# The last attention item of a local layer: key rotation on VectorE, and another order of TensorE's products

## What was changed

- The rotated keys of the layer's last item are added on VectorE, behind their cosine product; GpSimd leaves that add out.
- TensorE's `last_step`: both halves of the scores come before the first half of the output product; the transposes of the normalised rows come behind those of the first probabilities; the second half of the output product moves up to there; the first W1 chunk goes behind the first value product and the second probabilities' transposes, the second chunk behind the second value product.
- VectorE normalises behind the first lowering of scores, and splits the normalised rows behind the second.
- ScalarE scales and copies the normalised rows around the second exponentials instead of before the first.

```diff
@@ rotate_tile (GpSimd)
-                        if seq or adds_first_keys:
+                        if seq != vector_adds:
                             add_rotated(1, seq, this)
-                rotate_tile(0, layer_tiles, adds_first_keys=False)
-                for t in range(1, TILES):
+                rotate_tile(0, layer_tiles, vector_adds=0)
+                for t in range(1, TILES - 1):
                     rotate_tile(t, layer_tiles + t)
+                rotate_tile(TILES - 1, layer_tiles + TILES - 1, vector_adds=SEQS - 1)
@@ step (VectorE)
                     if not following:
                         statistics(layer_tiles, layer_tiles + 1)
-                        normalise(layer_tiles, layer_tiles + 1)
...
                     lower_scores(item, 0, last)
+                    if not following:
+                        normalise(layer_tiles, layer_tiles + 1)
...
+                    lower_scores(item, 1, last)
                     if not following:
                         split_xnT(layer_tiles + 1, first_xnT)
-                    lower_scores(item, 1, last)
                     if following:
                         times_sin(1, following, item)
                         sum_squares(1, following)
                         times_cos(1, following, item)
+                    if following and not second:
+                        add_keys(following)
@@ step (ScalarE)
                         act.activation(w1_hi_cols[:, :], fw[:, 0:W1_COLS], ACT.Copy).then_inc(w1_hi_done, 1)
-                        scaled_xnT(first_xn_bank, layer_tiles, layer_tiles + 1, first_xnT)
-                        leading_xnT(layer_tiles, layer_tiles + 1, first_xnT)
...
                     copy_probsT(item, 0, last)
+                    if not following:
+                        scaled_xnT(first_xn_bank, layer_tiles, layer_tiles + 1, first_xnT)
                     exponentials(item, 1)
+                    if not following:
+                        leading_xnT(layer_tiles, layer_tiles + 1, first_xnT)
                     copy_probsT(item, 1, last)
@@ last_step (TensorE)
                     turn_k(item)
+                    pe.wait_ge(kT_copied[seq], this)
                     pe.wait_ge(oT_split[previous.seq], previous.this)
+                    for half in range(2):
+                        scores(item, half, whole=True)
                     pe.wait_ge(attn_added[seq], item.before)
                     pe.wait_ge(wo_lo_done, layer + 1)
                     output(previous, 0, 2)
-                    pe.wait_ge(kT_copied[seq], this)
-                    scores(item, 0, whole=True)
-                    turn_xn(first_xn_bank, tile)
-                    scores(item, 1, whole=True)
                     pe.wait_ge(probs_ready[0][seq], this)
                     turn(1, probs[:, 0]..., probsT_ready[0][seq])
-                    pe.wait_ge(xnT_split, tile)
-                    pe.wait_ge(w1_lo_done, pieces[0])
-                    hidden_chunk(0, chunks_before)
+                    turn_xn(first_xn_bank, tile)
+                    output(previous, 1, 2)
                     pe.wait_ge(v_mixed[seq], item.before * DMA)
                     pe.wait_ge(probsT_copied[0][seq], this)
                     values(item, 0).then_inc(o_ready[0][seq], 1)
                     pe.wait_ge(probs_ready[1][seq], this)
                     turn(2, probs[:, 1]..., probsT_ready[1][seq])
-                    hidden_chunk(1, chunks_before)
+                    pe.wait_ge(xnT_split, tile)
+                    pe.wait_ge(w1_lo_done, pieces[0])
+                    hidden_chunk(0, chunks_before)
                     pe.wait_ge(probsT_copied[1][seq], this)
                     values(item, 1).then_inc(o_ready[1][seq], 1)
-                    output(previous, 1, 2)
+                    hidden_chunk(1, chunks_before)
```

More of the change, by code:

```diff
@@ L1335, in run_layer, with rotate_tile @@
                 layer_tiles = (layer * TILES + 1)
-                def rotate_tile(t, before, adds_first_keys=True):
+                def rotate_tile(t, before, vector_adds=None):
                     this = (before + 1)
@@ L1436, in times_cos, with add_keys @@
                     .then_inc(cos_done[i][item.seq], 1)
-            def add_first_keys(item):
+            def add_keys(item):
                 dve.wait_ge(cos_done[1][item.seq], item.this)
@@ L1549, in start @@
                     times_cos(1, first, None, pairs[2])
-                    add_first_keys(first)
+                    add_keys(first)
                 def step(previous, item, following, second):
```

## What the kernel has to compute

```python
def local_attention(q, k, v):            # windows of 64 see themselves and the window before
    sim = jnp.einsum('bhwie,bhwje->bhwij', bq, bk2) * QK_SCALE
    sim = jnp.where(mask, -jnp.finfo(sim.dtype).max, sim)
    attn = jax.nn.softmax(sim, -1)
    out = jnp.einsum('bhwij,bhwje->bhwie', attn, bv2)
def attn_layer(x, Wqkv, qs, ksc, Wo):
    q, k, v = jnp.split(x @ Wqkv, 3, -1)
    q = l2norm(q) * qs
    k = l2norm(k) * ksc
    q = q * cos * scale + rotate_half(q) * sin * scale
    k = k * cos * inv + rotate_half(k) * sin * inv
    return local_attention(q, k, v) ... @ Wo
def ffn_layer(x, g, bln, W1, b1, W2, b2):
    xn = (x - mu) / jnp.sqrt(var + 1e-05) * g + bln
    a, gate = jnp.split(xn @ W1 + b1, 2, -1)
    return a * jax.nn.gelu(gate, approximate=False) @ W2 + b2
for i in range(DEPTH):
    x = attn_layer(shift_tokens(x), ...) + x
    x = ffn_layer(shift_tokens(x), ...) + x
```

## Baseline

| | before |
|---|---|
| time, median of 3 runs | 3172.2 us (3171.68 to 3172.33) |
| the profiled execution: time, span | 3171.47 us, 3169.7 us |
| busy: PE / DVE / ACT / POOL | 2992.1 / 2204.6 / 1726.9 / 1309.4 us |
| granted TensorE clock, mean | 0.988 |

### Profiler output for the unedited kernel

One profiled execution on the slowest core, in us unless ns is written; L12 is line 12 of the kernel. 1 busy time (PEld: TensorE's weight loads), 2 busy tenths in 40 slices (PEclk: granted clock), 3 DMA queues, 4 the chain that ended last, 5 costly groups with the idle time before them and its releaser, 6 DMA issues.

```text
span 3169.7 us, 76747 instructions
## 1 busy us (share of the span) xinstructions
PE 2992.1 (94%) x31034; PEld 2616.3 (83%) x31034; DVE 2204.6 (70%) x3496; ACT 1726.9 (54%) x2719; POOL 1309.4 (41%) x1665
## 2 busy tenths in 40 slices
PE   7867969999999999999999999999999999999999
PEld 6646858888988888988888988879888889888889
DVE  6685757776577776677775677775677765777765
ACT  4565545555555555555555555555555555555554
POOL 1022344544344544254443344453345443445440
PEclk9998989999999999999999999999999999999999
DMA  3100010001110002110002200012100011100011
GB/s 136 41 1 6 17 52 21 20 19 53 56 49 20 19 22 61 46 50 20 19 20 75 61 21 20 19 41 61 55 21 19 20 53 55 49 20 19 22 35 51
DMA packets 84410, 115.80 MB, mean 37 GB/s; under 512 B 12876, under 2 KB 70746, under 8 KB 80730
## 3 DMA queue, kind: packets, MB, share of 16 engines
q1 hardware_dynamic: 71130, 67.98, 7.1%
q10 hardware_dynamic: 12928, 42.91, 5.3%
HBM read 55.93 MB, written 4.19 MB: 19 GB/s over the span
## 4 chain that ended last, share of the span: by engine, by line
PE 56%; DVE 16%; issue 6%; ACT 4%; POOL 3%; SPq 1%; DMA 1%; DVEq 0%; ACTq 0%; POOLq 0%
PE pair L1905 11%; DVE top L1461 7%; PE pair L2010 4%; PE pair L2012 4%; PE pair L2011 4%; DVE probs L1464 3%; DVE sums L1450 3%; PE pair L1962 3%; ACT probs L1719 3%; PE pair L1889 3%; PE pair L1891 3%; PE pair L1890 3%; PE pair L1946 3%; PE small L1911 3%; PE small L1913 3%
## 5 line engine op out<-in xcount | busy, mean ns | idle before, releaser
L1308 POOL TENSOR_TENSOR rot<-rot,sin_part 128x1024 f32<-128x1024 f32 x186 | 443.3, 2383 | 445.1 <-DVE rot L1435 445.1
L1719 ACT ACTIVATE probs<-probs 128x1024 f32<-128x1024 f32 x192 | 203.3, 1059 | 320.2 <-DVE probs L1464 320.2
L1315 POOL TENSOR_TENSOR rot<-rot,inverse 128x1024 f32<-128x1024 f32 x192 | 365.9, 1906 | 21.3 <-POOL rot L1308 0.4
L2010 PE MATMUL pair<-x_hi,w_hi 128*114 128x256 f32 (+1 forms) x1152 | 330.4, 287 | 4.7 <-DVE x_lo L1584 4.7
L2012 PE MATMUL pair<-x_hi,w_lo 128*114 128x256 f32 (+1 forms) x1152 | 324.9, 282 | 0.0
L2011 PE MATMUL pair<-x_lo,w_hi 128*114 128x256 f32 (+1 forms) x1152 | 323.9, 281 | 0.0
L1889 PE MATMUL pair<-wqkv_hi,x_hi 128*128 128x512 f32 x720 | 300.2, 417 | 2.4 <-DVE x_lo L1491 2.4
L1891 PE MATMUL pair<-wqkv_hi,x_lo 128*128 128x512 f32 x720 | 283.5, 394 | 0.0
L1890 PE MATMUL pair<-wqkv_lo,x_hi 128*128 128x512 f32 x720 | 281.6, 391 | 0.0
L1670 ACT ACTIVATE work<-pair 128x1024 f32<-128x1024 f32 x186 | 189.3, 1018 | 166.2 <-PE pair L1891 165.9
L1461 DVE TENSOR_REDUCE top<-pair 128x8 f32<-128x1024 f32 x192 | 234.1, 1219 | 54.6 <-PE pair L1947 54.6
(11 more groups left out here) (264 smaller groups left out, 9079.6 us busy)
## 6 DMA issues: line engine op xcount, KB each, us to landing
V<-V ACTq DMA_DIRECT2D x96, 260.0 KB, 2.9
probs<-in_attn_w SPq DMA_DIRECT2D x30, 512.0 KB, 3.5
fw<-in_ffn_w ACTq DMA_DIRECT2D x6, 2140.0 KB, 9.2
xs<-stream SPq DMA_DIRECT2D x192, 64.0 KB
xs<-stream SPq DMA_DIRECT2D x192, 63.5 KB
attn_rest<-in_attn_w SPq DMA_DIRECT2D x6, 1152.0 KB, 5.3
layer_tables<-in_rope SPq DMA_DIRECT2D x6, 1024.0 KB, 5.8
bit_raw<-in_bit_w SPq DMA_DIRECT2D x3, 1024.0 KB, 6.9
```

The costliest lines, as they stand in the source:

```text
L1308: pool.tensor_tensor(rot[i][:], rot[i][:], sin_part[i][:], ALU.add).then_inc(rotated[i][seq], 1)
L1315: pool.tensor_tensor(rot[i][:], rot[i][:], inv.to_broadcast([P, HEADS, HD]), ALU.mult)\
L2010: mm(out, w1_hi[:, c, at:at + n], x_hi[:, c, :, :], start=(c == 0), stop=False)
```

## Forecast, written ahead of the run

In each layer's last item TensorE waits on GpSimd's keys, then the softmax chain of VectorE, ScalarE and its own transposes. Gaining 0.3 to 2.0 us per layer, likeliest 1.3, six layers give 8 us: 3164.5 us, range 3156 to 3176.

## On the chip

Slower: a run takes 1.1% more time than it did.

The changed kernel takes 3206.57 us (median of 4, 3203.08 to 3208.05) against 3172.26 us before: a ratio of 1.0109, 95% interval 1.0096 to 1.0121. That is 34.3 us, or 5.7 us in each of the six layers.

The account below looks back on a forecast made before the run.

Parts of the forecast that it names:

- VectorE's idle 1.95 us before the values: VectorE's hole before the last item's values: 1.95 us of slack for second-tile rows that may load later, after the moved normalising.
- The key add fits VectorE's hole, and the keys are turned 1.8 us sooner: Last item's keys: an add of about 1.2 us fits VectorE's 1.56 us hole; keys turned about 1.8 us sooner.
- The split of the normalised rows falls behind the remainders: Between the two lowerings: the 2.48 us split leaves there and falls behind GpSimd's 6.74 us of W1 remainders.
- The probabilities and value products come 2 to 2.5 us sooner: Last item's softmax and value products: could come 2 to 2.5 us sooner, though not all of it arrives.
- The strongest way to slower: GpSimd's remainders hold up normalising, second-tile rows 4 us later, values 2 us later per layer: 3184 us; slower 0.17.
- The gain of 1.3 us in a layer: Likeliest net gain in each layer's last item, from 0.3 to 2.0 us; six layers give 8 us.

## Looking back

### Why the prediction was wrong

The forecast was 3164.5 us (3156 to 3176), faster; the kernel took 3206.57 us against 3172.26. Places in the last item of a layer are again counted in us from the moment at which VectorE takes up the values of the item before it. "The values" are VectorE's last step on an item's attention: it divides the value products by the softmax sums. "The remainders" are GpSimd's instructions that make the remaining parts of W1 and W2; those of W1 are three, of about 2.1 us each.

The step that failed is the one that let VectorE's idle 1.95 us before the values take up what the second tile's rows lose, with the normalising counted as free in its new place. Instead of coming up to 2 us sooner, the values came 4.4 us later.

**The main cause.** VectorE takes its work in program order, and there the values of the last item stand behind the statistics and the normalising of the second feed-forward tile. The change made those later, by moving the first tile's normalising, which triggers the load of the second tile's rows, behind the first lowering of scores. The values came about 4.4 us later in every layer (26.0 to 26.2 us behind the values of the item before, where it was 21.6 to 22.2). In the first layer TensorE was through with the value products at about 21.8 us, and VectorE, still at the second tile, took them up at 26.2. Taking the values ahead of the second tile in that queue, with TensorE's new order of products kept, brought the kernel to 3176.26 us: 30.3 of the 34.3 us gone. Putting only the first tile's normalising back ahead of the lowering brought it to 3179.77 us.

**What made that queue late.** Three things, in a layer. The two first-tile passes were held up by GpSimd's W1 remainders: 4.49 us instead of 0.73. Making GpSimd wait for them brought the values 1.9 us forward, to 24.2. That is what the first of the two passes lost, 2.37 us instead of 0.41: the rows are first asked for when it is done, at 12.20, and at 10.23 without the hold-up. A pass of the second tile was held up by a W2 remainder: 2.36 us instead of 0.41. With GpSimd waiting there as well the values came at about 22.3, another 1.9 us forward, and the kernel took 3179.24 us. The rest, some 0.6 us, is left when no normalising is held up: the rows were then still asked for 2.6 us later than before the change (10.23 against 7.59), because of the place of the normalising alone.

The Trainium skill, "SBUF — State Buffer", section "Who interferes with whom", says that VectorE and GpSimd share a pair of ports which one instruction holds to its end, and that `tensor_scalar` in its two-port mode and a `tensor_tensor` with two inputs in SBUF are among those that wait for it. The traces agree: each held-up normalising pass ended within 0.2 us of the end of a remainder, and the split of the rows took 2.48 us beside the remainders and 0.69 us without them, while the score reductions, which read PSUM, took 1.21 to 1.23 us with a remainder beside them or without.

**The clock on top.** TensorE idled for 4.44 us before the values' transposes in the first layer, and its granted clock was then 0.50, the 1.2 GHz level. From those transposes to the first output product it took 781.39 to 787.39, 6.00 us; the same products took 3.76 us before the change:

```profile
778.79 1.09 PE L1905 MATMUL pair<-ident,attn_rest 128*128 128x128 f32 x8 [0.15 <-DVE attn_rest L1482]
...
782.55 0.28 PE L1911 MATMUL small<-wo_hi,oT_hi 128*128 128x256 f32 x1
```

So the first layer's last item lost 4.6 us of late values and 2.2 us of clock. In the six layers this block took 5.31 to 6.51 us, 2.1 us too long in the mean. With only the hold-up by the W1 remainders removed the hole was still 3.94 us, the clock fell too, and the kernel took 3198.05 us, 26.4 us (4.4 us in a layer) over the kernel before for values only about 2.4 us late.

Point by point:

- *The key add fits VectorE's hole, and the keys are turned 1.8 us sooner.* Right: 1.23 us in the hole, keys 2.0 us sooner. But before the change GpSimd's add did not end shortly before the turning, as the forecast read it: it ended at 2.84 us, and the turning at 5.03 us waited for GpSimd's scaling of the keys, 1.90 us from 2.98 us on, which comes behind the add. Alone it was worth nothing (3173.05 us, ratio 1.0006, 0.9997 to 1.0015): it starts GpSimd's remainders sooner as well, one normalising pass is then held up for 2.14 us, and the first lowering comes 1.1 us later than before.
- *The split of the normalised rows falls behind the remainders.* Right: 0.69 us instead of 2.48.
- *The probabilities and value products come 2 to 2.5 us sooner.* This step failed. The second lowering began at 14.17 us, at 14.26 before the change: the hold-up had moved from the split to the normalising, which stands between the two lowerings. The first half's lowering did come 1.7 us sooner (7.35 us, 9.01 before), but the last value product started at 20.63 us in the first layer, at 20.31 before: the W1 chunk ahead of it, now the layer's first, waits for the split of the normalised rows. The forecast named the hold-up of the normalising, but only as the rival, and its likeliest sum took the normalising as free.
- *VectorE's idle 1.95 us before the values is slack that takes up what the second tile's rows lose.* This failed as well, and is what made the kernel slower. The rows were asked for 4.6 us later, and the W2 remainder's hold-up of a second-tile pass added 1.95 us; neither this second hold-up nor TensorE's clock was in the sum.
- *The strongest way to slower*, the normalising held up by GpSimd, the rows 4 us later and the values 2 us later, 3184 us, was the mechanism that came. It was given too little weight (0.17 for slower at all) and sized at less than half: the values came 4.4 us later.
- *The gain of 1.3 us in a layer* was there. With GpSimd waiting for the first normalising and the values taken ahead of the second tile, they came at 20.4 to 20.5 us, about 1.3 us sooner than before the change, and the kernel took 3165.29 us, ratio 0.998 (0.9971 to 0.9989). That this is the forecast's size is luck: the forecast had 2 to 2.5 us less a loss in the rows, while here the second probabilities' transposes were copied 2.3 us sooner (16.67 us, 19.0 before) and the last value product started only 1.1 us sooner (19.18 us, 20.31 before), behind a W1 chunk that had waited 0.94 us for the split of the normalised rows.

That TensorE's new order causes the loss by itself is ruled out: it is in the kernels of 3165.29, 3176.26, 3179.24 and 3179.77 us too. From the rows' request to the second sequence's statistics 9.9 us pass before and after the change; 6.2 us of them go until SyncE has issued the last of six transfers. Why that last one takes 2.68 us to issue, where the same transfer of the first sequence takes 0.93, was not tried.

### What to carry to other kernels

Before an engine's work is moved sooner, read what stands in its queue between there and the end: a step that waits for a transfer or another engine passes its delay on to all that follows it, whatever that needs. A short VectorE pass over SBUF that sits free beside an idle GpSimd can cost a whole GpSimd instruction in another place, so list what GpSimd does in the stretch where the pass will land, after the change has moved GpSimd's work too. A hole of some microseconds in TensorE is worth more than its length if the granted clock falls in it.

### What the runs showed of the hardware that was not expected

- Beside back-to-back GpSimd instructions of 2.1 us, VectorE got one normalising pass of 0.41 us done for each. Of the two passes, ready at 763.33 us while the first of three remainders was ending, one ended at 765.70, just behind the second remainder, and one at 767.8, behind the third. GpSimd lost nothing (6.34 us for the three, 6.32 where it had waited until the passes were done). Before the change it did lose some: the split, held up until the second remainder ended, was done 0.6 us into the third, which took 2.59 us.
- TensorE's granted clock was down behind the holes of 4.44 and 3.94 us before the values' transposes. Behind holes of about 2 us, in the kernel where GpSimd waits for both tiles' normalising, it was down in three layers (2.04, 2.09 and 2.32 us) and up in three (1.79, 2.02 and 2.06 us).
